# A graph kernel of 16 pipelined graphs: q and k staged in three long loads each, and orders of their own for the first graph and the last two

## The chip, the cores and the metric

The kernel runs on one core of a Trainium2 chip. The metric is the device time of one execution in microseconds (us). Engines: PE (matrix products, with PEld for its weight loads), DVE, ACT, POOL, and SP, which issues nearly all transfers.

## What is computed

The input is x, 16 graphs of 512 nodes with 128 features, and a 512x512 adjacency matrix for each. Four layers follow each other, each with a layernorm and relu ahead of it and its result added to x. Cut to what matters:

```python
h = relu(layernorm(x)); x = x + gcn(h, adj)        # prelu(adj @ (h @ W) + bias)
h = relu(layernorm(x)); x = x + laplacian(h, adj)  # softplus(xn @ W_self + (xn - s_out*adj*s_in @ xn) @ W_neigh)
h = relu(layernorm(x))                             # attention, 8 heads of 16
scores = einsum('bhqd,bhkd->bhqk', q, k) / 4 + log(adj + 1e-6)
x = x + (softmax(scores) @ v) @ Wo.T + bo
h = relu(layernorm(x))                             # convolution and message passing into a GRU cell
x_conv = relu(bn2(conv17(relu(bn1(conv1(h))))) + h)
s = h @ w_se.T + b_se; A = exp(-|s_i - s_j|^2) * adj
x_nmp = A @ relu(h @ w_msg.T + b_msg)
r, z = sigmoid(gi_r + gh_r), sigmoid(gi_z + gh_z)  # gi from [x_conv, x_nmp], gh from h
x = x + (1 - z) * tanh(gi_n + r * gh_n) + z * h
```

## The kernel before

A software pipeline of five stages goes over the graphs. `pipeline()` (L126) calls an engine's `iteration(head, front, att, newest_tail, late)` 20 times; call i, a **round**, has graph i as head (load of x, first layernorm), i-1 as front (the first two layers, and q, k, v), i-2 as att (attention), i-3 as newest_tail and i-4 as late (output projection, convolution, message passing, GRU). So in round 17 the last graph, 15, is in attention, no graph is in the front, and its tail follows in rounds 18 and 19. Each engine walks 100 slots in each round. Two tables, `SLOT` and `STEPS`, give the slot of each step (`due()` for steps in pieces); a tail's steps have slots 0 to 199, those from 100 on done as late. So the order of the instructions on each engine is written by these numbers, the same for every graph, and engines meet by semaphores.

**Attention.** q and k go through DRAM so that heads come to lie along the free axis. Each is split into three bf16 parts that add up to float32 accuracy (`q_part`, `k_part`, from `p_f`; the product with `minus_b`, L1112 for q and L1116 for k, leaves what is left over for the next part: the "rests"). A score is one matmul with 96 rows, six products of a part of q with a part of k, each 16 rows high. The row blocks of the staged tiles `q_st` and `k_st` are filled by SP:

```python
Q_PARTS = [0, 0, 1, 0, 2, 1]
K_PARTS = [0, 1, 0, 2, 0, 1]
for s, part in enumerate(Q_PARTS):
    sp.dma_start(q_st[HD * s:HD * s + HD, front.par, :, :],
                 q_dram[front.par, part].rearrange("(h d) n -> d h n", d=HD)
```

PE computes scores a first time for the row maxima: 16 pairs into `p_max` (L997, slots `max`), each reduced by DVE (L599, `take`). The maxima are turned, split and sent to three more rows of q_st. Then 16 pairs of scores again into `p_exp` (L1005, `scores`), exponentials on ACT (L832, `exp`), the product with the adjacency on DVE (L623, `probs`), and the product with v into `p_out` (L1018, `use`, 4 matmuls each). The first max pair of a graph waits for all staging loads of its q and k (`s_qst`, `s_kst`).

**Front.** `seq` (L1067) and the aggregation `agg` (L1075, 16 matmuls of a group each, four groups) are the first layer; `uv` (L1086) and `lap` (L1094) the second; L1107 and L1108 make q and k, L1121 makes v.

**Tail.** PE turns the attention output (L989, `ident,o_T`), later the normalized y, projects it (L1137), adds up x3 on DVE, and after a layernorm turns it for `conv1` (L1146) and `emb` (L1149). The convolution has 17 taps of three matmuls (L1156 to L1158, into `p_conv`); beside them stand the distances (L1166, L1173), whose exponentials POOL multiplies by the mask (L549), and the message product (L1181, `near,msg`, 4 row blocks into `p_out`, copied by ACT to `nmp_T`). The gates of the GRU are L1188, each six matmuls from `t_hT`, `nmp_T` and `xconv_T`: update gate and hidden gate into p_conv or p_out, reset gate into p_out, candidate. `new`, `back` (L989, `ident,h_n`) and `x4` end it; SP writes the output (L444).

**SP's queue** in one round, in order: x of the head (L420), adjacency of the front (L427, waits for the last probabilities of the attention graph whose place it takes), mask of the tail (L434), six rows of maxima (L440) with the output (L444) between, then q to DRAM (L448, after all three parts), k to DRAM (L450), six loads of q (L455), six of k (L460). Each wait holds all behind it.

Of the kernel before, what the change touches and what calls it, by code (L numbers as in the profile page):

```python
# [6 lines left out]
BF16 = mybir.dt.bfloat16  # L7
# [5 lines left out]
P = 128  # L13
# [10 lines left out]
Q_PARTS = [0, 0, 1, 0, 2, 1]  # L24
K_PARTS = [0, 1, 0, 2, 0, 1]
# [49 lines left out]
def due(slot, step):  # L75

    return [k for k, at in enumerate(STEPS[step]) if at == slot]
# [60 lines left out]
def build(nc, x, adj_t, weights, rows, params, conv2, out):  # L138
    ctx = ExitStack()
    with ctx:  # L140
# [110 lines left out]
        q_dram = nc.dram_tensor("q_dram", [2, 3, P, N], BF16).ap()  # L251
        k_dram = nc.dram_tensor("k_dram", [2, 3, P, N], BF16).ap()
# [63 lines left out]
        s_qd = sem("q_written")  # L316
        s_kd = sem("k_written")
# [78 lines left out]
        def _(sp):  # L396
# [18 lines left out]

            def iteration(head, front, att, newest_tail, late):
# [53 lines left out]
        def _(pool):  # L470
# [783 lines left out]
```

## Time and profile before

| | |
|---|---|
| median of 3 runs | 1371.98 us (1367.77 to 1372.86) |
| the profiled execution | 1374.17 us, span of its profile 1372.4 us |
| mean granted clock of PE | 0.953 of full speed |
| busy: PE, DVE, ACT, POOL | 1181.4 us (86%), 1012.6 (74%), 805.1 (59%), 301.8 (22%) |
| the chain that ended last | PE 47%, DVE 35%, ACT 8%, issue 5%, DMA 2%, POOL 2% |
| moved by DMA | 83.76 MB, mean 61 GB/s |

The span runs from the first to the last instruction of the profiled execution. A share of busy time is a mean over the whole span: the first and last rounds, where the pipeline is not full, and the rounds between have different limits. The chain is followed back from the last instruction, at each step to what released it. "issue" is time in which an engine waited for nothing that the profile shows.

### The profile page before, as it was taken

Reading aid. Unit: us, or ns where it says so; the run is one execution under the profiler, and the core shown is the slowest. Engines: PE = TensorE matmul, PEld = TensorE weight load, DVE = VectorE, ACT = ScalarE, POOL = GpSimd, SP = SyncE. Lnnn points to the kernel's source line nnn. Section 1 sums busy time; section 2 is a strip of 40 time slices with the busy share of each in tenths; the row PEclk is TensorE's granted clock in tenths of the full one; section 3 lists DMA queues with packets and bytes.
Section 4 is the critical chain, followed back from the end, with each engine's and each line's share of the span. In section 5 each row is a group of like instructions: output and inputs, shape, how many; then the busy total and the mean of one; then the engine's idle time right before and its main releaser. Section 6 shows DMA issues by size and latency. Waiting matters only on the chain.

```text
span 1372.4 us, 17822 instructions
## 1 busy us (share of the span) xinstructions
PE 1181.4 (86%) x5840; PEld 656.6 (48%) x5840; DVE 1012.6 (74%) x2441; ACT 805.1 (59%) x1553; POOL 301.8 (22%) x342
## 2 busy tenths in 40 slices
PE   2446899898989999898989999898989999898876
PEld 2223364555545464545545453645545453644343
DVE  1337587988979696988879696988879696976741
ACT  2225558484756657584856667584857667572522
POOL 4202031311404031311304031312303031300101
PEclk9667799999999999999999999999999999998989
DMA  4050604224060605123050606033060606041100
GB/s 119 1 107 1 139 1 73 75 43 97 10 138 9 139 9 95 52 52 88 22 127 9 139 9 121 26 57 83 31 117 9 138 9 131 9 64 37 39 8 8
DMA packets 82477, 83.76 MB, mean 61 GB/s; under 512 B 8144, under 2 KB 66000, under 8 KB 82384
## 3 DMA queue, kind: packets, MB, share of 16 engines
q1 hardware_dynamic: 82384, 82.61, 28.3%
q8 instruction: 47, 0.77, 0.2%
q14 instruction: 46, 0.38, 0.1%
HBM read 65.42 MB, written 16.78 MB: 60 GB/s over the span
## 4 chain that ended last, share of the span: by engine, by line
PE 47%; DVE 35%; ACT 8%; issue 5%; DMA 2%; POOL 2%; SPq 1%; POOLq 0%; DVEq 0%; ACTq 0%
DVE maxes L599 13%; PE p_out L1018 7%; PE p_exp L1005 6%; PE p_max L997 4%; PE p_conv L1188 3%; PE p_out L1188 3%; ACT pr L832 3%; PE p_f L1094 3%; PE p_out L1181 3%; DVE f_stat L582 2%; PE p_f L1086 2%; DVE pr L623 2%; PE p_conv L1156 2%; PE p_conv L1157 2%; PE p_conv L1158 2%
## 5 line engine op out<-in xcount | busy, mean ns | idle before, releaser
L599 DVE TENSOR_REDUCE maxes<-p_max 128x1 f32<-128x512 f32 x512 | 326.0, 680 | 127.1 <-PE p_max L997 126.4
L623 DVE SCALAR_TENSOR_TENSOR pr<-adj_T,pr 128x1024 f32<-128x1024 f32 x256 | 302.6, 1218 | 20.3 <-ACT pr L832 20.2
L832 ACT ACTIVATE pr<-p_exp 128x512 f32<-128x512 f32 x512 | 277.6, 596 | 60.7 <-PE p_exp L1005 57.5
L997 PE MATMUL p_max<-k_st,q_st 96*128 96x512 bf16 x512 | 175.0, 398 | 51.6 <-DVE maxes L599 30.6
L1005 PE MATMUL p_exp<-q_st,k_st 99*128 99x512 bf16 x512 | 167.8, 386 | 17.6 <-ACT pr L832 14.8
L1018 PE MATMUL p_out<-pr,vals 128*32 128x512 f32 x1024 | 137.6, 613 | 3.0 <-ACT o_T L848 3.0
L1156 PE MATMUL p_conv<-conv_h,w_conv2h 128*128 128x512 f32 x272 | 131.9, 485 | 3.4 <-DVE conv_l L740 3.4
L997 PEld LDWEIGHTS p_max<-k_st,q_st 96*128 96x128 bf16 x512 | 49.0, 99 | 139.3 <-DVE maxes L599 93.9
L506 POOL TENSOR_SCALAR t_var<-t_mom 128x4 f32<-128x4 f32 x16 | 3.7, 230 | 491.3 <-DVE t_mom L586 491.3
L1005 PEld LDWEIGHTS p_exp<-q_st,k_st 99*128 99x128 bf16 x512 | 45.9, 98 | 134.2 <-ACT pr L832 101.6
L1157 PE MATMUL p_conv<-conv_h,w_conv2l 128*128 128x512 f32 x272 | 108.4, 399 | 0.0
L1158 PE MATMUL p_conv<-conv_l,w_conv2h 128*128 128x512 f32 x272 | 107.8, 396 | 0.0
L506 POOL TENSOR_SCALAR f_var<-f_mom 128x4 f32<-128x4 f32 x64 | 26.4, 413 | 291.7 <-DVE f_mom L586 291.7
L549 POOL TENSOR_TENSOR near<-near,mask_T 128x512 f32<-128x512 f32 x64 | 79.5, 1282 | 35.4 <-ACT near L953 35.4
L824 ACT ACTIVATE f_h<-x,f_shift,f_rstd 128x128 f32<-128x128 f32 x128 | 52.8, 483 | 41.4 <-DVE f_shift L592 41.4
L1075 PE MATMUL p_f<-seq,adj_T 128*128 128x129 f32 x512 | 71.7, 287 | 0.7 <-ACT seq L861 0.7
L1075 PEld LDWEIGHTS p_f<-seq,adj_T 128*128 128x128 f32 x512 | 69.0, 204 | 4.6 <-ACT seq L861 1.7
L1094 PEld LDWEIGHTS p_f<-u_scaled,adj_T 128*128 128x128 f32 x512 | 66.0, 191 | 9.5 <-ACT u_scaled L885 2.4
L1094 PE MATMUL p_f<-u_scaled,adj_T 128*128 128x128 f32 x512 | 67.1, 275 | 1.7 <-ACT u_scaled L885 1.7
L509 POOL TENSOR_TENSOR f_rstd<-f_var,half_pow 128x4 f32<-128x4 f32 x64 | 65.9, 1029 | 10.1 <-POOL f_var L506 2.4
L539 POOL TENSOR_TENSOR x2b<-x,row 128x512 f32<-128x512 f32 x16 | 20.5, 1280 | 202.5 <-DVE x L705 202.5
L1156 PEld LDWEIGHTS p_conv<-conv_h,w_conv2h 128*128 128x128 f32 x272 | 52.3, 192 | 23.0 <-DVE conv_l L740 8.4
(178 smaller groups left out, 2000.2 us busy)
## 6 DMA issues: line engine op xcount, KB each, us to landing
adj_T<-adj_t SPq DMA_DIRECT2D x16, 1024.0 KB, 8.0
mask_T<-adj_t SPq DMA_DIRECT2D x16, 1024.0 KB, 10.5
q_st<-q_dram SPq DMA_DIRECT2D x96, 128.0 KB, 4.8
k_st<-k_dram SPq DMA_DIRECT2D x96, 128.0 KB, 8.0
q_dram<-q_part SPq DMA_DIRECT2D x16, 384.0 KB, 2.6
k_dram<-k_part SPq DMA_DIRECT2D x16, 384.0 KB, 3.1
x_in<-x SPq DMA_DIRECT2D x16, 256.0 KB, 9.2
out<-x SPq DMA_DIRECT2D x16, 256.0 KB, 2.4
```

Source lines behind the costliest of these rows:

```text
L599: dve.tensor_reduce(maxes[:, h, 2 * half + b:2 * half + b + 1], p_max[:, b, :], AX.X, ALU.max).then_inc(s_mx, 1)
L623: dve.scalar_tensor_tensor(out=pr[:, r, :, :], in0=adj_T[:, att.par, t, :].unsqueeze(1).to_broadcast([P, 2, N]), scalar=ADJ_EPS, in1=pr[:, ...
L832: act.activation(pr[:, k % RING, b, :], p_exp[:, b, :], ACT.Exp).then_inc(s_e, 1)
L997: pe.matmul(p_max[:, b, :], q_st[0:SCORE_ROWS, att.par, h, qb * P:qb * P + P], k_st[0:SCORE_ROWS, att.par, h, :], start=True, stop=True).t ...
L1005: pe.matmul(p_exp[:, b, :], k_st[0:SCORE_ROWS + MAX_ROWS, att.par, h, t * P:t * P + P], q_st[0:SCORE_ROWS + MAX_ROWS, att.par, h, :], star ...
L1018: last = pe.matmul(p_out[HW * j:HW * j + HW, :], vals[:, att.par, t, h, :], pr[:, k % RING, b, :], start=(t == 0), stop=(t == NT - 1), ski ...
L1075: last = pe.matmul(p_f4[:, i, 0:D + 1], adj_T[:, front.par, t, i * P:i * P + P], seq[:, t, :], start=(t == 0), stop=(t == NT - 1))
L1094: last = pe.matmul(p_f[:, 0, i * P:i * P + P], adj_T[:, front.par, t, i * P:i * P + P], u_scaled[:, t, :], start=(t == 0), stop=(t == NT - 1))
L1156: pe.matmul(p_conv[:, :], w_conv2h[:, k, :], conv_h[:, k:k + N], start=(k == 0), stop=False)
L1157: pe.matmul(p_conv[:, :], w_conv2l[:, k, :], conv_h[:, k:k + N], start=False, stop=False)
L1158: mm = pe.matmul(p_conv[:, :], w_conv2h[:, k, :], conv_l[:, k:k + N], start=False, stop=(k == TAPS - 1))
L1188: last = pe.matmul(dst, w_gru[:, k, cols * D:cols * D + D], rhs[:, :], start=(n == 0), stop=(n == len(rows_in) - 1))
```

## The change

Two things change. **Orders**: `SLOT` and `STEPS` stay as they are for graphs 1 to 13; graph 0 gets tables `FIRST_*`, graph 14 `NEXT_*`, graph 15 `LAST_*`. Every place that read `SLOT[...]` or `due(slot, step)` now asks by graph. **Staging**: the parts of the six products stand in another order, so that equal parts of q are neighbours and parts of k run 0, 1, 2, then 0, 1, then 0. In DRAM, q and k are laid out with d outside and head inside, so that a row of q_st is 8 KB in one piece. Each part has a write, and a semaphore, of its own. q is loaded in three transfers of 48, 32 and 16 rows, the first two reading one part three and two times; k in three too, of 3, 2 and 1 parts. The six products of a score are the same, added in another order.

```diff
-Q_PARTS = [0, 0, 1, 0, 2, 1]
-K_PARTS = [0, 1, 0, 2, 0, 1]
+Q_PARTS = [0, 0, 0, 1, 1, 2]
+K_PARTS = [0, 1, 2, 0, 1, 0]
+RUNS = [(0, 3), (3, 2), (5, 1)]
...
+NEXT_STEPS = dict(STEPS,
+    max=(0, 1, 3, 6, 16, 27, 27, 35, 41, 43, 45, 47, 49, 52, 55, 60),
...
+def slot_of(graph, step):
+    table = FIRST_SLOT if graph.c == 0 else LAST_SLOT if graph.c == B - 1 else NEXT_SLOT if graph.c == B - 2 else SLOT
+    return table[step]
...
-        q_dram = nc.dram_tensor("q_dram", [2, 3, P, N], BF16).ap()
-        k_dram = nc.dram_tensor("k_dram", [2, 3, P, N], BF16).ap()
+        q_dram = nc.dram_tensor("q_dram", [2, 3, HD, HEADS * N], BF16).ap()
+        k_dram = nc.dram_tensor("k_dram", [2, 3, HD, HEADS * N], BF16).ap()
...
+            def write_part(dram, part):
+                return sp.dma_start(dram.rearrange("d (h n) -> h d n", h=HEADS), part)
...
-                    wait_alone(sp, s_qs, front.count(3, 3), s_passed_sp)
-                    sp.dma_start(q_dram[front.par].rearrange("a p n -> p a n"), q_part[:, :, :]).then_inc(s_qd, 16)
-                    wait_alone(sp, s_ks, front.count(3, 3), s_passed_sp)
-                    sp.dma_start(k_dram[front.par].rearrange("a p n -> p a n"), k_part[:, :, :]).then_inc(s_kd, 16)
+                    for part in range(3):
+                        wait_alone(sp, s_qs, front.count(3, part + 1), s_passed_sp)
+                        write_part(q_dram[front.par, part], q_part[:, part, :]).then_inc(s_qd[part], 16)
+                        wait_alone(sp, s_ks, front.count(3, part + 1), s_passed_sp)
+                        write_part(k_dram[front.par, part], k_part[:, part, :]).then_inc(s_kd[part], 16)
 
                     wait_alone(sp, s_ep, (front - 2).count(2 * EXPS, 2 * EXPS), s_passed_sp)
-                    wait_alone(sp, s_qd, front.count(16, 16), s_passed_sp)
-                    for s, part in enumerate(Q_PARTS):
-                        sp.dma_start(q_st[HD * s:HD * s + HD, front.par, :, :],
-                                     q_dram[front.par, part].rearrange("(h d) n -> d h n", d=HD)
+                    for run, (first, count) in enumerate(RUNS):
+                        wait_alone(sp, s_qd[run], front.count(16, 16), s_passed_sp)
+                        sp.dma_start(q_st[HD * first:HD * (first + count), front.par, :, :],
+                                     q_dram[front.par, run].unsqueeze(0).to_broadcast([count, HD, HEADS * N])
                                      ).then_inc(s_qst[front.par], 16)
-                    wait_alone(sp, s_kd, front.count(16, 16), s_passed_sp)
-                    for s, part in enumerate(K_PARTS):
-                        sp.dma_start(k_st[HD * s:HD * s + HD, front.par, :, :],
-                                     k_dram[front.par, part].rearrange("(h d) n -> d h n", d=HD)
-                                     ).then_inc(s_kst[front.par], 16)
+                    for part in range(3):
+                        wait_alone(sp, s_kd[part], front.count(16, 16), s_passed_sp)
+                    for first, count in RUNS:
+                        sp.dma_start(k_st[HD * first:HD * (first + count), front.par, :, :],
+                                     k_dram[front.par, 0:count]).then_inc(s_kst[front.par], 16)
```

ACT's waits for the old writes, before it fills `q_part` and `k_part` anew, are now on the semaphore of the part.

**The order, SP's queue, staging of one graph.** SP issues the transfers; shapes are of what is written. Before:

```order
L448 DMA q_dram<-q_part 128x3x512
L450 DMA k_dram<-k_part 128x3x512
L455 DMA q_st<-q_dram 16x8x512 x6
L460 DMA k_st<-k_dram 16x8x512 x6
L420 DMA x_in<-x 128x4x128
L427 DMA adj_T<-adj_t 128x4x512
```

With the change, from the last two of the six writes on (L507 is `write_part`, L549 and L555 the loads):

```order
L507 DMA q_dram<-q_part 8x16x512
L507 DMA k_dram<-k_part 8x16x512
L549 DMA q_st<-q_dram 48x1x4096
L549 DMA q_st<-q_dram 32x1x4096
L549 DMA q_st<-q_dram 16x4096
L555 DMA k_st<-k_dram 48x4096
L555 DMA k_st<-k_dram 32x4096
L555 DMA k_st<-k_dram 16x4096
L513 DMA x_in<-x 128x4x128
```

Two writes become six, q and k in turn, and twelve loads of 16 rows become six of 48, 32 and 16.

**The order on PE at the start of round 17**: the last uses of graph 14's probabilities, a gate of graph 13, the first scores of graph 15. Before:

```order
L1005 MATMUL p_exp<-q_st,k_st 128x512 x4
L1018 MATMUL p_out<-pr,vals 32x512 x12
L1188 MATMUL p_out<-t_hT,w_gru 128x512
L1188 MATMUL p_out<-nmp_T,w_gru 128x512
L1188 MATMUL p_out<-xconv_T,w_gru 128x512
L997 MATMUL p_max<-k_st,q_st 128x512 x2
L989 MATMUL p_exp<-ident,o_T 128x128 x8
L997 MATMUL p_max<-k_st,q_st 128x512 x2
L1188 MATMUL p_out<-t_hT,w_gru 128x512
```

With the change (L1097 exponent scores, L1110 use, L1280 gates, L1089 max scores, L1081 turns):

```order
L1097 MATMUL p_exp<-q_st,k_st 128x512 x2
L1110 MATMUL p_out<-pr,vals 32x512 x12
L1089 MATMUL p_max<-k_st,q_st 128x512 x2
L1280 MATMUL p_out<-t_hT,w_gru 128x512
L1280 MATMUL p_out<-nmp_T,w_gru 128x512
L1280 MATMUL p_out<-xconv_T,w_gru 128x512
L1089 MATMUL p_max<-k_st,q_st 128x512 x2
L1081 MATMUL p_exp<-ident,o_T 128x128 x8
L1089 MATMUL p_max<-k_st,q_st 128x512 x2
```

The first pair of max scores moved ahead of the reset gate, the second ahead of the turn of the attention output.

**The order on PE in the last tail**, graph 15, after the last distance pair. Before:

```order
L1158 MATMUL p_conv<-conv_l,w_conv2h 128x512
L1181 MATMUL p_out<-near,msg 128x512 x4
L1156 MATMUL p_conv<-conv_h,w_conv2h 128x512
L1157 MATMUL p_conv<-conv_h,w_conv2l 128x512
L1158 MATMUL p_conv<-conv_l,w_conv2h 128x512
...
L1158 MATMUL p_conv<-conv_l,w_conv2h 128x512
L1188 MATMUL p_conv<-t_hT,w_gru 128x512
L1188 MATMUL p_conv<-nmp_T,w_gru 128x512
L1188 MATMUL p_conv<-xconv_T,w_gru 128x512
L1188 MATMUL p_out<-t_hT,w_gru 128x512
L1188 MATMUL p_out<-nmp_T,w_gru 128x512
L1188 MATMUL p_out<-xconv_T,w_gru 128x512
L1188 MATMUL p_out<-t_hT,w_gru 128x512
```

With the change (L1250 tap, L1273 message product, L1280 gates):

```order
L1250 MATMUL p_conv<-conv_l,w_conv2h 128x512
L1273 MATMUL p_out<-near,msg 128x512 x4
L1280 MATMUL p_out<-t_hT,w_gru 128x512
L1280 MATMUL p_out<-nmp_T,w_gru 128x512
L1280 MATMUL p_out<-xconv_T,w_gru 128x512
L1280 MATMUL p_conv<-t_hT,w_gru 128x512
L1280 MATMUL p_conv<-nmp_T,w_gru 128x512
L1280 MATMUL p_conv<-xconv_T,w_gru 128x512
L1280 MATMUL p_out<-t_hT,w_gru 128x512
L1280 MATMUL p_conv<-nmp_T,w_gru 128x512
```

The message product moved from among the taps (seven stood behind it) to behind the last of them, and the gate into p_out, the reset gate, ahead of the one into p_conv.

## Rows read from the trace of the kernel before

**Rows 1.** Windows: stretch, length, PE, PEld, DVE, ACT, POOL busy us; clock, DMA share, GB/s
```profile
86.00:163.00 77.00, 55.02 (x238) 25.19 (x238) 51.14 (x106) 39.38 (x77) 11.21 (x14) 0.77 0.26 46
163.00:241.30 78.30, 72.96 (x355) 42.18 (x355) 59.42 (x146) 48.36 (x95) 18.16 (x20) 0.92 0.30 63
241.30:1238.50 997.20, 922.65 (x4742) 516.79 (x4743) 817.51 (x1967) 649.26 (x1257) 234.21 (x258) 1.00 0.31 66
1238.50:1309.20 70.70, 60.42 (x251) 27.47 (x251) 52.44 (x104) 29.48 (x53) 6.20 (x6) 0.88 0.08 29
1309.20:1372.40 63.20, 42.94 (x143) 25.09 (x143) 15.83 (x52) 15.80 (x26) 6.21 (x6) 0.85 0.03 9
```

**Rows 2.** Timeline of SP's queue at the end of round 14: start, us, engine, line, operation
```profile
1068.08 0.38 SPq L448 DMA_DIRECT2D q_dram<-q_part  x1
1070.06 0.36 SPq L450 DMA_DIRECT2D k_dram<-k_part  x1
1070.72 2.81 SPq L455 DMA_DIRECT2D q_st<-q_dram  x6
1073.65 2.73 SPq L460 DMA_DIRECT2D k_st<-k_dram  x6
```

**Rows 3.** The tiles k_st, then q_st, same place: issue to landing
```profile
DMA to landing us min/median/max: 6.7/8.1/9.2
...
DMA to landing us min/median/max: 3.6/5.0/6.3
```

**Rows 4.** Timeline of PE at the start of round 15
```profile
1085.22 0.59 PE L997 MATMUL p_max<-k_st,q_st 96*128 96x512 bf16 x2
```

**Rows 5.** Waits of PE, over rounds 4 to 16, then before round 3
```profile
PE p_max L997 <- issue: 3.9, 8, 1.2
...
PE p_max L997 <- issue: 2.9, 1, 2.9
```

**Rows 6.** DMA in 1074:1083 (loads of q and k), then in 1086:1088 (adjacency)
```profile
DMA packets 1290, 1.17 MB, mean 130 GB/s; under 512 B 144, under 2 KB 1290, under 8 KB 1290
...
DMA packets 416, 0.82 MB, mean 410 GB/s; under 512 B 16, under 2 KB 16, under 8 KB 416
```

**Rows 7.** Timeline of PE at the end of round 16
```profile
1222.24 0.39 PE L1116 MATMUL p_f<-k_part,minus_b 128*128 128x512 bf16 x1
...
1226.10 1.06 PE L1018 MATMUL p_out<-pr,vals 128*32 128x512 f32 x8 [0.19 <-ACT o_T L848]
...
1231.72 3.13 PE L1018 MATMUL p_out<-pr,vals 128*32 128x512 f32 x24
1235.64 1.10 PE L1188 MATMUL p_out<-t_hT,w_gru 128*128 128x512 f32 x2 [0.79 <-ACT o_T L848]
...
1238.46 0.59 PE L997 MATMUL p_max<-k_st,q_st 96*128 96x512 bf16 x2
```

**Rows 8.** The chain that ended last: 0:92, then 86:166
```profile
70.76 2.54 DMA q_dram<-q_part
...
78.50 7.35 DMA k_st<-k_dram
...
90.03 1.71 PE p_f L1067 x8
```

**Rows 9.** Timeline of the last tail
```profile
1316.23 0.60 PE L989 MATMUL p_exp<-ident,y 128*128 128x128 f32 x4
...
1340.73 0.60 PE L1173 MATMUL p_exp<-dr_T,dl_T 128*128 128x512 bf16 x2 [0.43 <-ACT dr_T L946]
...
1342.78 0.59 PE L1173 MATMUL p_exp<-dr_T,dl_T 128*128 128x512 bf16 x2 [0.76 <-ACT near L953]
...
1343.91 4.42 PE L1181 MATMUL p_out<-near,msg 128*128 128x512 f32 x8
...
1353.22 0.75 DVE L787 SCALAR_TENSOR_TENSOR xconv_T<-p_conv,bn_scale,t_hT 128x512 f32<-128x512 f32 x1 [18.10 <-PE p_conv L1158]
...
1354.87 1.10 PE L1188 MATMUL p_conv<-t_hT,w_gru 128*128 128x512 f32 x2 [1.69 <-ACT xconv_T L960]
```

More of the change, by code:

```diff
@@ new lines @@
+FIRST_STEPS = dict(STEPS,
+    max=(9, 14, 15, 16, 17, 30, 43, 43, 44, 45, 46, 46, 49, 50, 54, 61),
+    take=(0, 17, 17, 19, 20, 26, 36, 39, 42, 46, 49, 50, 50, 56, 56, 59),
+    scores=(45, 52, 53, 57, 59, 63, 64, 72, 75, 77, 86, 87, 91, 95, 98, 99),
+    exp=(52, 61, 61, 67, 69, 70, 71, 75, 76, 78, 82, 84, 90, 91, 99, 99),
+    probs=(52, 56, 60, 61, 76, 77, 80, 97, 97, 99, 99, 99, 99, 99, 99, 99),
+    use=(62, 63, 68, 68, 81, 86, 86, 91, 95, 96, 96, 99, 99, 99, 99, 99),
+    qpart=(79, 80, 89),
+    kpart=(79, 87, 91),
+    qrest=(90, 97),
+    krest=(93, 98),
+    agg=(20, 20, 22, 28),
+    lap=(74, 77, 78, 78),
+    colsum=(0, 20, 39, 52),
+    conv2=(37, 38, 38, 38, 39, 39, 41, 44, 59, 60, 62, 65, 67, 71, 72, 83, 84),
+    near=(47, 53),
+    mask=(60, 64, 65, 72),
+    nmp=(47, 60, 64, 64))
@@ new lines @@
+NEXT_STEPS = dict(STEPS,
+    max=(0, 1, 3, 6, 16, 27, 27, 35, 41, 43, 45, 47, 49, 52, 55, 60),
+    take=(0, 0, 0, 4, 17, 19, 25, 33, 48, 49, 50, 51, 52, 53, 55, 59),
+    scores=(46, 47, 51, 58, 61, 63, 71, 72, 74, 77, 82, 84, 86, 91, 96, 98),
+    exp=(51, 52, 56, 57, 58, 70, 70, 72, 76, 79, 81, 81, 82, 91, 91, 95),
+    probs=(53, 55, 60, 61, 76, 85, 91, 91, 97, 98, 99, 99, 99, 99, 99, 99),
+    use=(68, 68, 70, 70, 78, 80, 84, 85, 94, 94, 98, 98, 99, 99, 99, 99),
+    qpart=(76, 79, 81),
+    kpart=(77, 80, 85),
+    qrest=(76, 83),
+    krest=(82, 84),
+    agg=(18, 19, 21, 23),
+    lap=(49, 50, 54, 57),
+    colsum=(12, 15, 28, 30),
+    conv2=(39, 39, 39, 39, 40, 42, 42, 48, 58, 60, 63, 65, 68, 69, 82, 83, 87),
+    dist=(40, 45),
+    near=(40, 41),
+    mask=(125, 167, 171, 198),
+    nmp=(45, 50, 54, 56))
@@ new lines @@
+LAST_STEPS = dict(STEPS,
+    max=(0, 1, 3, 6, 6, 23, 26, 28, 40, 41, 44, 47, 49, 53, 55, 59),
+    take=(0, 1, 1, 4, 19, 29, 38, 38, 52, 57, 59, 69, 69, 71, 77, 78),
+    scores=(47, 49, 54, 55, 60, 64, 68, 71, 75, 80, 84, 87, 90, 91, 96, 98),
+    exp=(46, 46, 51, 54, 66, 72, 74, 75, 79, 79, 84, 88, 94, 98, 99, 99),
+    probs=(69, 74, 82, 83, 85, 85, 85, 86, 86, 87, 90, 90, 92, 92, 99, 99),
+    use=(68, 68, 74, 74, 78, 79, 84, 86, 92, 93, 96, 97, 98, 99, 99, 99),
+    qpart=(77, 79, 82),
+    kpart=(77, 81, 86),
+    qrest=(75, 86),
+    krest=(83, 89),
+    agg=(16, 17, 19, 26),
+    lap=(49, 52, 53, 58),
+    colsum=(0, 12, 14, 27),
+    conv2=(33, 34, 34, 35, 35, 36, 39, 41, 47, 51, 58, 60, 61, 61, 66, 69, 69),
+    dist=(40, 51),
+    near=(45, 48),
+    mask=(185, 199, 199, 199),
+    nmp=(70, 73, 83, 99))
@@ L862, in iteration @@
                                            ACT.Copy).then_inc(s_seq, 1)
-                        for t in due(slot, "colsum"):
+                        for t in due(slot, "colsum", front):
                             if t == 0:
@@ L946, in iteration @@
                             act.activation(dr_T[:, :], p_exp[:, 1, 0:N // 2].bitcast(BF16), ACT.Copy).then_inc(s_dc, 1)
-                        for half in due(at, "near"):
+                        for half in due(at, "near", tail):
                             act.wait_ge(s_dp, tail.count(2, half + 1))
@@ L1050, in iteration @@
                             exp_scores(att, k)
-                        for k in due(slot, "use"):
+                        for k in due(slot, "use", att):
                             if k == 0:
@@ L1088, in iteration @@
                             last.then_inc(s_uv, 1)
-                        for i in due(slot, "lap"):
+                        for i in due(slot, "lap", front):
                             if i == 0:
@@ L1168, in iteration @@
                             last.then_inc(s_dT, 1)
-                        for half in due(at, "dist"):
+                        for half in due(at, "dist", tail):
                             pe.wait_ge(s_dc, tail.count(1, 1))
```

215 lines of the change are left out of this document (118 added, 97 removed).

## The prediction

> **What bounds the kernel.** I read the times by stretch first, then SP's queue, then the tensor engine around one change of round, then the chain at both ends. A round is one pass of the loop over slots; round r has graph r-2 in attention, r-1 in the front, r-3 and r-4 in the tail. In rounds 4 to 16, thirteen rounds, PE is busy 922.65 of 997.20 us, 93%, at the full granted clock [rows 1]: 76.7 us a round, set by PE's work, not by a wait. The ends differ: round 2 has PE busy 55.0 of 77.0 us, and from the last probabilities used at 1309.2 there are 63.2 us with PE busy 42.9; both show a granted clock below full speed, and the first 86 us are one chain.
>
> The second limit is the staging of q and k. SP writes q at 1068.08 and k at 1070.06, issues six loads of q from 1070.72, six of k from 1073.65 [rows 2]; the last k load lands 9.2 us after its issue [rows 3], at some 1085.1, counting from the last start, 1075.9 (1073.65 + 2.73 less one issue). PE's first score matmul stands at 1085.22, and with no idle time before it [rows 4]. So the landing comes just when PE arrives. Over rounds 4 to 16 PE waited there for 3.9 us in all, longest 1.2; only before round 3 was it 2.9 [rows 5]. Staging that is earlier gains little in the steady rounds; staging that is later is paid in every one. From the k write to the landing are 15.1 us. While these loads run the queue moves 130 GB/s; the adjacency load behind them moves 410 [rows 6].
>
> **Staging, bytes and issues.** Per graph two writes of 384 KB become six of 128 KB, twelve loads become six; q and k stay at 1.57 MB. SP spent 2.81 + 2.73 us on twelve issues, some 0.46 each; now six take 2.8, and four more writes 1.7, all but the last before k's last part is ready. The first q load no longer stands 0.66 behind the last k write but about 0.45 (no wait on the whole q write): 0.2 us earlier. What is queued behind SP's waits on a part is only the staging itself: q's third write waits behind k's second, and x and the adjacency load are issued some 1.9 us earlier where nothing else holds them. ACT's waits on the old writes are a round old and cost nothing, with that round as cover.
>
> What the new loads take no row shows. Bounds: at 410 GB/s the 0.79 MB of k take 1.9 us after a k write that lands 3.1 after its issue, with some 2.0 us of fixed time (3.6 for the first q load less its 1.0 of data): a landing 7 us after the write instead of 15, so 8 us earlier. Downwards, if few DMA engines carry a load, an engine at 410/16 = 25.6 GB/s needs 0.32 us for 8 KB; that end is worked out under the second rival. I take the value of the nearest row, the same tensors on the same queue: 130 GB/s, 12 us for all, landing 0.2 us earlier. In the first graph q's third part is written at 70.76 and the last load lands 7.35 after 78.50 [rows 8]. Now the order of writes lets the first load go at about 72.75 instead of 73.4: **-0.6**. In the steady rounds 0.2 a round, and no more than the waits of rows 5: **-2**.
>
> **Rounds 2 and 3.** Order: seq of graph 1 no longer stands behind three pairs of score matmuls that wait for k, and DVE takes five pairs before graph 1's first sum instead of six. In the chain seq holds 1.71 at 90.03, behind the scores [rows 8]. One reduction pair (1.3) and part of the 1.7 go: **-1.5**. The rest of that chain keeps its steady order. In rounds 0 and 1 graph 0 is alone; of its order only colsum 0 before the turned copy moves, in 1.3 us where ACT waited anyway: 0.
>
> **Rounds 16 and 17.** The first scores of graphs 14 and 15 now stand ahead of the reset gate of graphs 12 and 13 (and of graph 15's first turn), and the last k rest of graph 15 stands nearer the end. In the trace the last rest is at 1222.24, the first score at 1238.46 [rows 7], of which the gate and its wait before it are 1238.46 - 1234.85 = 3.6 (1234.85 is the end of the uses at 1231.72 + 3.13; the gate itself 2.8, the wait 0.8). For graph 15 what stands between now: one tap (three passes of 0.23) 0.7, three pairs of scores 1.4 with one wait of 0.5, one use 1.0, v 0.9 as a use, the update gate 2.7, three uses 3.1: 10.3 us. The landing is 14.9 after the write, and that as much after the rest as in the round shown, so PE stands for 4.6. For graph 14 gate and turn (3.6 + 0.7) leave and one use (1.0) joins: PE arrives 12 us after, stands for 2.5. With the gates queued behind: **+7.1**. What waits there further: ACT's tanh, DVE's products of the candidate, the turned output.
>
> **The last tail.** Graph 14's update gate, 2.7 us, leaves the crowded end of round 17: **-2.8**. It then stands, with reset, candidate and hidden gate, ahead of graph 15's turn of y: from the last use to it PE has three gates at 2.7 and the turn of the attention output, 0.9, so 9.0 us, against 7.0 now (1316.23 less 1309.2 [rows 9], with two gates, that turn and a wait of 0.8). DVE and ACT finish graph 14's state behind it; the x3 sum then comes 0.9 later, the shift behind graph 14's three state products 1.4 later. The taps start **+1.4** late. Then the gain: now the message product waits between its row blocks for POOL's masks and takes 4.42, and seven taps stand behind it; two distance pairs wait 0.43 and 0.76 [rows 9]. Moved behind the taps, with taps covering POOL's masking, the taps end 5.6 earlier, at 1347.6 where DVE took over at 1353.22; the product follows, eight passes at 0.45 (a gate's six take 2.7), 3.6, and its copy, 0.6; the gates can start at 1351.8 instead of 1354.87, 3.1 earlier, and the reset gate, whose result the state chain waits for, has one pair, 0.9, less ahead of it: **-4.0**. If the masks ended behind the taps, half of that would go. Round 17 before that: PE's small waits and the half clock at its start leave room; the new order has eight pairs of scores before conv1 instead of seven. I take **-2**, between +3 and -6, since PE is busy 60.4 of its 70.7.
>
> Sum: -0.6 -2 -1.5 +7.1 -2.8 +1.4 -4.0 -2 = -4.4 on the profiled 1374.17, 1369.8. That execution is 2.2 above the median of the three runs, so **1368 us**, -0.3%. About 0.5%, 6.9 us, is what a measurement of this kernel can tell from no change: the case straddles the boundary on the faster side. Its own range is 1360 to 1376.
>
> **First rival: the loads are fast.** Rows of 8 KB to 48, 32 and 16 partitions go nearer 410 than 130 GB/s; the k loads then land 5 to 8 us earlier. For it: only loads into 16 partitions run at 130, 2 KB rows into 128 run at 410 [rows 6]. Against: the bytes are the same, and no load of few partitions was fast. Then the first graph gains 5.5, the wait before round 3 2.9, the steady waits 3.9 and the adjacency load perhaps 2 more, the +7.1 is 0: -5.5 -1.5 -2.9 -5.9 -2.8 +1.4 -4.0 -2 = -23.2, median **1349**.
> The Trainium skill (SBUF — State Buffer, Door 1: The DMA port swizzle) has partitions 0 to 63 on 8 of 16 ports; half of 410 GB/s would be an estimate of 205 for them, and give most of this gain. By that rule, the trace agrees for 16 partitions, 4 ports, with 130.
>
> **Second rival: slower, the q loads run on few DMA engines.** The source of the q loads is a copy count (3, then 2) ahead of 16 rows, the destination 48 or 32 rows; every transfer in the trace has 16 or 128 as outer size on both sides. Were the load dealt out by the outer size of its source, two engines get 16 + 16 + 1 rows of q and 6 of k, 39 rows of 8 KB: at 0.32 us 12.5 us and 2.0 fixed, a landing as now; but where two engines write into the partitions that now share the 130 GB/s, a row can take twice as long or more, 16 x 0.32 = 5 us later. The worst bound, a row at 130/16 GB/s, is 1 us a row, 26 us later. It decides from a landing 0.3 us later than now. At 2 us later: 14 boundaries x 2 = 28, and some 6 at the first graph and rounds 16 and 17: 1368 + 34, about **1402**. Against it: the idle PE is made up in part by ACT and DVE.
> The Trainium skill states this rule (DMA: Bandwidth & Descriptors, Rules for kernel authors): a leading zero-stride broadcast of c copies confines a DMA to at most c engines. No row here shows it.
>
> **Third rival: the ends give nothing.** A wait as before round 3, 2.9 us, is followed by a granted clock of 0.92 over that round, which is 78.3 us against 76.7 [rows 1]; twice that at rounds 16 and 17 is +3, and without the -2 of round 17 and half the -4.0: **1375**, slower than forecast, within 0.5%.
>
> **Chances.** Forecast 0.38, first rival 0.30, second 0.25, third 0.07. Of the forecast a third falls below -0.5% and a little above it; all of the first is faster; the second slower with few exceptions; worse ends make up the rest. Faster by over 0.5% 0.43, within 0.5% 0.24, slower 0.33. The range 1346 to 1402 takes in the first rival's value and the second's at 2 us; left out are a landing over 2 us late and the faster end of the first.
>
> **What would show it.** In SP's queue of a steady round, the k landing against its write: 14.9 (forecast), 7 to 10 (first), over 15.4 (second), with PE waiting at the first score in every round. PE's idle before the first score of round 17: 4.6, or 0, or more. At the end, message product behind the last tap, and from the last use to the end 60.6 instead of 63.2 us. A steady round other than 76.7 by over 0.5 us makes the forecast wrong.

## The result, and the profile after

The change is slower: 1535.23 us median (1532.73 to 1537.88, 4 runs) against 1369.88 (1365.86 to 1372.86, 4 runs), a ratio of 1.1209 with a 95% interval of 1.1171 to 1.1248. The forecast was 1368, its range ended at 1402. The profiled execution took 1532.73 us with a span of 1530.9, so 158.5 more than before.

Windows of the changed kernel, cut at the same events as [rows 1] (first score of graph 0, 1, 2 and 15, end of PE's work in attention, end; the last cut is at 1475.5, because graph 14's update gate now stands behind the last use, which ends at 1472.7). Columns: stretch, length, busy us of PE, PEld, DVE, ACT and POOL, granted clock of PE, DMA share, GB/s.

```profile
93.20:177.70 84.50, 52.73 (x231) 23.25 (x232) 51.13 (x106) 39.29 (x77) 11.29 (x14) 0.78 0.23 56
177.70:264.00 86.30, 67.43 (x350) 38.45 (x351) 59.52 (x146) 47.54 (x93) 18.34 (x20) 0.92 0.24 55
264.00:1407.00 1143.00, 951.98 (x4742) 534.79 (x4743) 818.63 (x1967) 651.80 (x1257) 233.55 (x258) 0.94 0.23 57
1407.00:1475.50 68.50, 61.60 (x259) 28.93 (x260) 52.27 (x104) 29.86 (x54) 6.25 (x6) 0.90 0.07 22
1475.50:1530.90 55.40, 39.60 (x143) 23.59 (x141) 16.04 (x52) 15.32 (x25) 6.92 (x6) 0.87 0.03 10
```

The thirteen rounds in the middle went from 997.2 to 1143.0 us: **87.9 a round instead of 76.7**, and that alone is 145.8 of the 158.5. Ahead of them 22.7 us are added (264.0 against 241.3), and behind them the kernel is 10.0 us shorter (123.9 against 133.9). PE is busy 951.98 us in the thirteen rounds, 83% instead of 93%. The waits of PE at the first scores (us in total, times, longest; the first scores at both ends of the stretch are counted in), against 3.9 in all in [rows 5]:

```profile
PE p_max L1089 <- issue: 137.1, 14, 14.1
```

Eleven of the fourteen last 8.2 to 9.8 us; those before the first scores of graphs 2, 14 and 15 last 12.8, 12.9 and 14.1.

The same place as [rows 2 to 4], two rounds earlier: SP's queue, then PE, then the chain that ended last, then the landings of the three k loads.

```profile
1027.86 0.58 SPq L507 DMA_DIRECT2D k_dram<-k_part  x1
1028.63 2.01 SPq L549 DMA_DIRECT2D q_st<-q_dram  x3
1030.89 1.25 SPq L555 DMA_DIRECT2D k_st<-k_dram  x3
```

```profile
1041.94 1.02 PE L1280 MATMUL p_out<-xconv_T,w_gru 128*128 128x512 f32 x2
1051.63 1.01 PE L1089 MATMUL p_max<-k_st,q_st 96*128 96x512 bf16 x2 [8.67 <-issue]
```

```profile
1030.28 18.73 DMA q_st<-q_dram
1049.01 2.62 issue
```

```profile
DMA to landing us min/median/max: 6.8/7.6/19.8
```

The three k loads count up one semaphore, so only the last number is the landing of all. PE is through with the gate at 1042.96, 15.1 us after the last write (1027.86), which is where the rows landed before, and then stands 8.67 us. The k loads are issued sooner after the write than in [rows 2] (all six loads in 3.5 us); what is late is a load of q, 18.73 us under way, and everything issued behind it on the same DMA engines. In these rounds the last k load lands 22.9 us after the first q load is issued (1051.5, its start at 1031.7 and 19.8, less 1028.63), against 14.4 before (1085.1 less 1070.72).

A wait costs more than its length. Windows of PE behind it: the first 4.4 us of the round, then the next stretch.

```profile
1051.60:1056.00 4.40, 4.37 (x15) 2.92 (x15) 2.48 (x4) 0.72 (x2) 0.00 (x0) 0.58 0.13 48
1057.00:1065.00 8.00, 7.09 (x52) 5.76 (x51) 7.72 (x20) 3.52 (x9) 0.00 (x0) 1.00 0.00 1
```

PE was idle for 8.67 us and then ran at a granted clock of 0.58 for 4.4 us, so in part at 1.2 GHz, the lower of its two levels. Over the thirteen rounds the mean clock is 0.94 instead of 1.00, and PE is busy for 29.3 us more with the same 4742 products: 2.3 us a round. The other 116.5 of the 145.8 are idle time, 9.0 a round, and together they make the 11.2.

### The profile page after: what moved, and what is told of

It is laid out like the page before. It is cut to its first block, busy times and chain, and to the rows that moved or that the text cites. A ratio compares the mean times of both kernels' runs of the same rounds, so it can differ in the third digit from the quotient of the medians.

```text
span 1530.9 us, 17978 instructions
## 1 busy us (share of the span) xinstructions
PE 1202.2 (79%) x5840; PEld 670.1 (44%) x5840; DVE 1014.9 (66%) x2441; ACT 806.5 (53%) x1553; POOL 302.2 (20%) x342
## 4 chain that ended last, share of the span: by engine, by line
PE 32%; DVE 30%; DMA 21%; issue 6%; ACT 6%; SPq 2%; POOL 2%; DVEq 0%; POOLq 0%; ACTq 0%
DMA q_st<-q_dram 19%; DVE maxes L693 10%; PE p_max L1089 5%; PE p_exp L1097 4%; DVE pr L717 2%; DVE f_stat L676 2%; PE p_out L1280 2%; PE p_f L1178 2%; PE p_f L1186 2%; PE p_out L1110 2%; PE p_out L1273 2%; ACT f_h L918 2%; PE p_conv L1248 2%; PE p_conv L1249 2%; PE p_conv L1250 2%
## 5 line engine op out<-in xcount | busy, mean ns | idle before, releaser
L1089 PE MATMUL p_max<-k_st,q_st 96*128 96x512 bf16 x512 | 184.0, 421 | 202.2 <-issue 151.5
L1097 PE MATMUL p_exp<-q_st,k_st 99*128 99x512 bf16 x512 | 166.4, 386 | 14.1 <-ACT pr L926 11.1
L1089 PEld LDWEIGHTS p_max<-k_st,q_st 96*128 96x128 bf16 x512 | 50.0, 102 | 291.0 <-issue 182.0
L1110 PE MATMUL p_out<-pr,vals 128*32 128x512 f32 x1024 | 140.0, 605 | 3.9 <-ACT o_T L942 3.4
L1250 PE MATMUL p_conv<-conv_l,w_conv2h 128*128 128x512 f32 x272 | 107.1, 394 | 0.0
L1097 PEld LDWEIGHTS p_exp<-q_st,k_st 99*128 99x128 bf16 x512 | 45.8, 98 | 129.3 <-ACT pr L926 94.2
L961 ACT ACTIVATE soft<-adj_T 128x512 bf16<-128x512 f32 x32 | 20.1, 628 | 142.6 <-DMA adj_T<-adj_t 142.6
```

The source lines that it names most:

```text
L1089: pe.matmul(p_max[:, b, :], q_st[0:SCORE_ROWS, att.par, h, qb * P:qb * P + P], k_st[0:SCORE_ROWS, att.par, h, :], start=True, stop=True).t ...
L1097: pe.matmul(p_exp[:, b, :], k_st[0:SCORE_ROWS + MAX_ROWS, att.par, h, t * P:t * P + P], q_st[0:SCORE_ROWS + MAX_ROWS, att.par, h, :], star ...
L1110: last = pe.matmul(p_out[HW * j:HW * j + HW, :], vals[:, att.par, t, h, :], pr[:, k % RING, b, :], start=(t == 0), stop=(t == NT - 1), ski ...
L1250: mm = pe.matmul(p_conv[:, :], w_conv2h[:, k, :], conv_l[:, k:k + N], start=False, stop=(k == TAPS - 1))
```

## The experiments

Five theories on the middle rounds: **A**, the copied q loads run on as many DMA engines as they make copies, 3 and 2; **B**, the new orders stall the engines; **C**, rows of 8 KB into few partitions are slow, however they are dealt out; **D**, the few partitions hold the loads at 130 GB/s as before; **E**, any copied source costs the whole, by its addresses. F to K are theories on single runs, told in the expectations.

**1. Orders alone** (`e1_orders`): the staging of before put back under the new orders.

```diff
-                    for part in range(3):
-                        wait_alone(sp, s_qs, front.count(3, part + 1), s_passed_sp)
-                        write_part(q_dram[front.par, part], q_part[:, part, :]).then_inc(s_qd[part], 16)
...
+                    sp.dma_start(q_dram[front.par].rearrange("a p n -> p a n"), q_part[:, :, :]).then_inc(s_qd, 16)
+                    for s, part in enumerate(Q_PARTS):
+                        sp.dma_start(q_st[HD * s:HD * s + HD, front.par, :, :],
```

> The changed kernel with the staging of the kernel before (two writes, twelve loads of 16 rows, the old order of the parts); the new orders of graphs 0, 14 and 15 stay. Theory A (the 163 us are the q loads, which run on as many DMA engines as they copy their part, 3 and 2): 1355 to 1372, rounds of graphs 1 to 13 76.7 us, from graph 15's first score to the end about 124 instead of 133.9. Theory B (the orders stall the engines behind scores that come too early): over 1450. Theory C (rows of 8 KB into few partitions are slow, however they are dealt out): as A here.

Measured: 1374.78 us, ratio 1.0018 (1.0005 to 1.0032). From graph 3's first score to graph 14's a round is 76.8 us, as in the kernel before over the same graphs. B falls. The size is 2.8 over the upper end of my expectation: the orders by themselves are worth nothing with the old staging.

**2. Staging alone** (`e2_staging`): `slot_of` and `due` return the steady tables for all graphs.

```diff
-    table = FIRST_SLOT if graph.c == 0 else LAST_SLOT if graph.c == B - 1 else NEXT_SLOT if graph.c == B - 2 else SLOT
+    table = SLOT
```

> The changed kernel with the steady order for every graph; only the staging is new. Theory A and C: as slow as the change or a little slower, 1530 to 1550: rounds of 87.5, first score at 93. Theory B: within 1% of 1370.

Measured: 1535.93 us, ratio 1.1195 (1.1172 to 1.1218). The whole loss is in the staging, and with it the orders are worth less than the measurement tells.

**3. No copied source** (`e3_q16`): the same writes, the same DRAM layout, rows of 8 KB, but the 48 rows are three loads and the 32 rows two (PE's wait counts six loads instead of three).

```diff
-                        sp.dma_start(q_st[HD * first:HD * (first + count), front.par, :, :],
-                                     q_dram[front.par, run].unsqueeze(0).to_broadcast([count, HD, HEADS * N])
-                                     ).then_inc(s_qst[front.par], 16)
+                        for c in range(count):
+                            sp.dma_start(q_st[HD * (first + c):HD * (first + c + 1), front.par, :, :],
+                                         q_dram[front.par, run]).then_inc(s_qst[front.par], 16)
```

> The change, but the q loads of 48 and 32 rows are made as three and two loads of 16 rows, so no source has a copy count ahead of its rows; q_dram, the writes, the k loads, rows of 8 KB and the orders stay. Theory A: no stretch with 2 or 3 rows under way, last landing 10 to 12 us after the first q load instead of 20 to 21; rounds at 76.7; 1345 to 1365. Theory C: landing stays near 20, 1500 or more. Theory D (half-way: the few partitions bound it at 130 GB/s as before): landing at 12 us, steady rounds as before, 1360 to 1370.

Measured: 1359.78 us, ratio 0.9912 (0.9895 to 0.9930): **three more issues on SP take 175 us off the change**. C falls. The k loads of a middle round, and the two ends of it on PE:

```profile
L555 SPq DMA_DIRECT2D k_st<-k_dram x3: 303/413/415, 683.0 to 683.8; - x3
...
DMA to landing us min/median/max: 7.7/8.5/9.6
```

```profile
693.39 1.02 PE L1280 MATMUL p_out<-xconv_T,w_gru 128*128 128x512 f32 x2
694.25 0.60 PE L1089 MATMUL p_max<-k_st,q_st 96*128 96x512 bf16 x2
```

The landing is at 693.4, 13.3 us after the first q load (680.08), and PE comes at 694.25 with no wait. A steady round is 76.2 us. The landing is 1.3 us later than the 10 to 12 that A had, and the time 0.2 under D's range; D does not contradict A, as a rate of some 140 GB/s with all engines busy (experiment 9) is the limit that is left once the copies are gone.

**4. The same with the steady order** (`e4_q16_steady`): edits of 2 and 3 together.

> As the run with q loads of 16 rows, but with the steady order for every graph. Theory A: what the new staging is worth by itself once q is dealt to 16 engines: 1355 to 1372, and the difference to the run with the orders is what these are worth, 5 to 12 us. Theory C: over 1500.

Measured: 1362.08 us, ratio 0.9931 (0.9915 to 0.9947). So without the copied loads the staging gains 0.7%. The orders are 2.3 us better on it, not the 5 to 12 that I expected, and the two intervals overlap a little.

**5 and 6. One copied load left.** `e5_keep48` keeps the load of 48 rows as in the change and splits the one of 32, `e6_keep32` the other way round.

```diff
+                        if count == 3:
+                            sp.dma_start(q_st[HD * first:HD * (first + count), front.par, :, :],
+                                         q_dram[front.par, run].unsqueeze(0).to_broadcast([count, HD, HEADS * N])
+                                         ).then_inc(s_qst[front.par], 16)
+                            continue
```

> The change with only one of its two copied loads left: q's 48 rows still come from one part read three times; the 32 rows are two loads of 16. Theory A counts rows of 8 KB on the busiest DMA engine: 16 + 3 + 6 = 25 of them on three engines against 16 + 16 + 1 + 6 = 39 on two in the change. At 0.4 to 0.5 us a row the last k load lands 14 to 16 us after the first q load (20.5 in the change, 12.8 with no copied load), a steady round is 77 to 79 us, in all 1370 to 1400, and the stretch with few rows under way shows three at once. Rival E (any copied source costs the whole, by its address pattern): as slow as the change.

> The change with only q's load of 32 rows copied (one part read twice); the 48 rows are three loads of 16. Theory A: 3 + 16 + 1 + 6 = 26 rows on two engines, landing 14 to 16 us after the first q load, 1370 to 1400, two rows under way at the end. Rival E: near 1535.

Measured: 1470.74 and 1467.60 us, ratios 1.0734 (1.0696 to 1.0772) and 1.0712 (1.0680 to 1.0744). Both are half-way, so E falls: each copied load costs by itself. But the size is missed: the landing came 19 to 20 us after the first q load, not 14 to 16, and a round is 83; the times lie 70 us above the 1370 to 1400 that I expected. My price of 0.4 to 0.5 us a row was a mean of the change. It hides two prices, which the packets of the trace show: 0.7 to 1 us a row while all 16 engines carry rows into few partitions, and 0.3 to 0.65 later. Sixteen late, cheap rows went, and two or three dear ones came, since the split load adds a row on every engine for each of its parts. So A counts the engines rightly, but a count of rows alone does not give the time.

**7. Less traffic beside** (`e9_hold`): the change itself, but x, the adjacency and the mask wait for the landing.

```diff
+                    wait_alone(sp, s_qst[front.par], front.loads() * len(RUNS), s_passed_sp)
+                    wait_alone(sp, s_kst[front.par], front.loads() * len(RUNS), s_passed_sp)
```

> The change itself, copied loads and all, but SP waits for the landing of q and k before it issues x, adjacency and mask. In the change a row of 8 KB took 0.31 us while nothing else ran and 0.5 to 0.65 while the adjacency rows ran beside it. Theory H (the adjacency load takes half of the engines that still carry q rows): about 31 rows behind the first 8 at 0.31 us, landing 17 to 18 us after the first q load instead of 22.4, a round of 82 to 84 instead of 87.5, 1460 to 1490, unless the later adjacency becomes the next wait (then its 6 to 8 us come back and the time is 1520 or more). Rival I (the row time is the engine's own): landing still 22, 1535.

Measured: 1506.67 us, ratio 1.0973 (1.0951 to 1.0994), 28.6 less than the change; landing 20.5 us after the first q load, a round some 85.5. That is outside both ranges (1460 to 1490 for H, 1535 for I): the traffic beside costs about 2 us a round, not 5. What this run gives is a clear view, since nothing else is under way. Windows of one staging (the last three columns are PE's granted clock, DMA share and GB/s):

```profile
669.00:672.00 3.00, 2.37 (x11) 0.73 (x13) 2.42 (x3) 2.59 (x7) 0.00 (x0) 1.00 1.01 178
673.50:678.50 5.00, 4.80 (x22) 1.74 (x16) 0.35 (x1) 1.75 (x3) 0.00 (x0) 1.00 0.20 64
679.50:681.50 2.00, 0.00 (x0) 0.00 (x0) 0.00 (x0) 0.00 (x0) 0.00 (x0) 1.00 0.13 53
682.50:684.00 1.50, 0.00 (x0) 0.00 (x0) 0.00 (x0) 0.00 (x0) 0.00 (x0) 0.50 0.07 27
```

Shares of 1/16 are 0.06, of 2/16 0.13, of 3/16 0.19. First all sixteen engines work, at 178 GB/s; then **three** (0.20, 64 GB/s), then **two** (0.13, 53 GB/s), then one (0.07, 27 GB/s): the 48 rows, the 32 rows, and what is left on the busiest. The last engine by itself moves 27 GB/s, a row of 8 KB in 0.31 us. With run 3 that shows theory A.

**8. Only the first graph's order** (`e8_q16_first`), on loads of 16 rows: `NEXT` and `LAST` tables taken out.

> q loads of 16 rows as in the third run, with the order of the first graph alone; graphs 14 and 15 keep the steady order. With all orders this was 1359.8, with none 1362.1. My -1.5 for the first graph's order: 1360.5 to 1361.5, and the last two graphs' orders are worth 1 or less, because what they gain behind graph 15's first score (about 9 us) they pay in front of it. If the first graph's order gives nothing: 1362.

Measured: 1362.08 us, ratio 0.9934 (0.9912 to 0.9956), the same median as with no order. The first graph's order gives nothing that shows. The last two graphs' orders are worth the 2.3 us between runs 3 and 8, whose intervals overlap. By the traces it is a gain and a loss: from graph 15's first score to the end 124.8 us instead of 134.6, but that score comes 6.3 later (1233.06 against 1226.75).

**9. Six row blocks in DRAM** (`e7_rep96`): part 0 written three times, part 1 twice, for q and k, then one load of 96 rows each.

```diff
+                        for s, of in enumerate(Q_PARTS):
+                            if of == part:
+                                write_part(q_dram[front.par, s], q_part[:, part, :]).then_inc(s_qd[part], 16)
...
+                        sp.dma_start(staged[0:SCORE_ROWS, front.par, :, :], dram[front.par].rearrange("s d n -> (s d) n")
```

> The change with all six row blocks of q and of k written to DRAM in the order of q_st and k_st (twelve writes of 128 KB instead of six), and one load of 96 rows each. Theory F (130 GB/s is what loads into 16 partitions get, and more partitions at once get more): the 96 rows move at over 250 GB/s, landing 6 to 9 us after the first load is issued; steady rounds 76.2 all the same, since PE bounds them, but the waits at the first scores of graphs 0, 1, 14 and 15 (8.6, 4.4, 2.2, 5.7) shrink: 1343 to 1352. Rival G (rows of 8 KB, or the queue, bound it near 150): 1357 to 1365, or more since SP issues more.

Measured: 1358.05 us, ratio 0.9913 (0.9883 to 0.9944). The DMA view while only these loads run, after it for `e3_q16` (the last loads of 16 rows, then 48 and 32):

```profile
DMA packets 149, 1.09 MB, mean 272 GB/s; under 512 B 16, under 2 KB 16, under 8 KB 16
```

```profile
DMA packets 101, 0.43 MB, mean 142 GB/s; under 512 B 50, under 2 KB 50, under 8 KB 50
```

```profile
DMA packets 96, 0.57 MB, mean 191 GB/s; under 512 B 26, under 2 KB 26, under 8 KB 26
```

The same bytes in the same rows move at 142 GB/s into 16 partitions at a time (130 in [rows 6]), at 191 into 48 and 32, at 272 into 96. So theory F holds for the load: it lands 8.6 to 9.9 us after the first issue. For the time it does not: 1358.05 lies outside its 1343 to 1352 and in the range of rival G. The gain is given back ahead of the load, since one load can only start when the last write has landed, about 3 us later, and by six more writes.

**10. q in six row blocks, k as in the change** (`e11_qrep`): nine writes, loads of 48, 32 and 16 rows for both.

```diff
+                        for copy in range(3 - part):
+                            write_part(q_dram[front.par, RUNS[part][0] + copy], q_part[:, part, :]
...
-                                     q_dram[front.par, run].unsqueeze(0).to_broadcast([count, HD, HEADS * N])
+                                     q_dram[front.par, first:first + count]).then_inc(s_qst[front.par], 16)
```

> The change with part 0 of q written three times to DRAM and part 1 twice, so that q is loaded in 48, 32 and 16 rows with no copied source; k as in the change; all orders. Nine writes, six loads. Theory F: loads into more partitions move at 160 to 190 GB/s instead of 131, the landing comes 11 to 12 us after the first q load (12.8 with q in loads of 16), and as the first load need not wait for the last write: 1355 to 1359. Rival G: 1359 to 1362.

Measured: 1354.88 us, ratio 0.9874 (0.9858 to 0.9891), a little better than expected. Landing 11.1 to 12.4 us after the first q load; the wait at graph 15's first score is 4.12 instead of 5.68.

**11. The early scores moved back** (`e10_max4`), on loads of 16 rows with all orders.

```diff
-    max=(0, 1, 3, 6, 16, 27, 27, 35,
+    max=(2, 3, 4, 7, 16, 27, 27, 35,
...
-    take=(0, 0, 0, 4, 17, 19, 25, 33,
+    take=(1, 2, 3, 7, 17, 19, 25, 33,
```

The same in the `LAST` table, where the first five pairs go to 2, 3, 4, 7, 7 and the first four reductions to 1, 2, 3, 7.

> q loads of 16 rows with all orders (1359.8), but the first four pairs of max scores and their reductions of graphs 14 and 15 go back to the steady slots, so that the gate and the turn of the attention output stand ahead of the first pair again. Theory J (the early scores are what the last orders pay): the waits of 2.2 and 5.7 at the first scores shrink to 0 and about 1.2 by the gate and its wait (3.6) and the turn (0.9), 1354 to 1357. Rival K (the time comes back behind, PE being the bound): 1359 to 1361.

Measured: 1354.37 us, ratio 0.9871 (0.9856 to 0.9886), 5.4 less than with the early scores. Theory J holds, K falls. The first score of graph 15 with the early scores (`e3_q16`), then without:

```profile
1233.06 1.01 PE L1089 MATMUL p_max<-k_st,q_st 96*128 96x512 bf16 x2 [5.68 <-issue]
1233.87 1.91 PE L1280 MATMUL p_out<-t_hT,w_gru 128*128 128x512 f32 x2
```

```profile
1227.60 1.10 PE L1280 MATMUL p_out<-t_hT,w_gru 128*128 128x512 f32 x2 [0.79 <-ACT o_T L942]
1228.54 1.02 PE L1280 MATMUL p_out<-nmp_T,w_gru 128*128 128x512 f32 x2
1229.39 1.02 PE L1280 MATMUL p_out<-xconv_T,w_gru 128*128 128x512 f32 x2
1230.25 1.04 PE L1081 MATMUL p_exp<-ident,o_T 128*128 128x128 f32 x8
1232.42 0.59 PE L1089 MATMUL p_max<-k_st,q_st 96*128 96x512 bf16 x2 [1.13 <-issue]
```

The gate and the turn now run while the rows land; 1.13 of the 5.68 is left.

**12. Both** (`e12_qrep_max4`): 10 and 11 together.

> Both of the two runs before: q replicated in DRAM, and the first scores of graphs 14 and 15 back behind the gate. If both theories hold, the waits at the last two first scores are gone: 1351 to 1356, the best of all. If only one holds: 1356 to 1359.

Measured: **1349.71 us** (1347.47 to 1351.67), ratio 0.9837 (0.9822 to 0.9852), better than both kernels. No wait is left at the last two first scores:

```profile
1226.92 1.04 PE L1082 MATMUL p_exp<-ident,o_T 128*128 128x128 f32 x8
1228.02 0.59 PE L1090 MATMUL p_max<-k_st,q_st 96*128 96x512 bf16 x2
```

## Why the prediction was wrong

**The step that failed is the staging**, in its rate and in its rival's price; and a term for the clock was missing.

- *"I take the value of the nearest row, the same tensors on the same queue: 130 GB/s, 12 us for all, landing 0.2 us earlier."* Rows of the trace with an outer size of 16 or 128 on both sides were no measure of a load whose source has an outer size of 3 or 2. That difference stood in the text, as the second rival, at a chance of 0.25. It is what happened.
- In that rival the count was right (two engines with 39 rows of 8 KB) and the price was not. I gave two prices, 12.5 us at 0.32 a row and 26 us later at 1 us a row, and put the rival's time at a landing 2 us late, for which no row spoke; from that comes the range's end at 1402. Measured: some 8 rows at 0.7 to 1 us while all engines carry rows, the rest at 0.3 to 0.65, 39 in all by 22.9 us after the first issue: 8.6 us late against before, counted from the last write (23.7 against 15.1). At that delay my own sum, 14 boundaries x 8.6, gives 120, near the measured 9.0 of added idle time a round.
- What the sum had no term for is the clock behind a wait: 29.3 us of PE's busy time in the thirteen rounds. The third rival had it, from the round behind the 2.9 us wait in [rows 1], and used it only for the ends.

The Trainium skill (DMA: Bandwidth & Descriptors, Rules for kernel authors) confines a DMA with a leading broadcast of c copies to at most c engines. By that rule, the trace agrees: DMA shares of 3/16 and 2/16 above. I had cited it and weighed it below a rate measured on other shapes.

**The first rival** (fast loads) was right in its direction: without copied sources, loads into 48 and 32 partitions ran at 191 GB/s, and from the last write to the landing it took 13.3 to 14.2 us in run 3 and 12.2 to 13.2 in run 10, against 15.1: 1 to 3 us earlier, not 5 to 8. Its landing 7 us after the write had 2.0 us of fixed time, while its own two numbers, 3.6 less 1.0, give 2.6. In run 4, the new staging with the steady order, the thirteen rounds take 990.4 us, 6.8 less than before: more than the 2 of the forecast, and near this rival's 5.9. A later landing would have to be paid, but from here on an earlier one gives nothing, since PE bounds the rounds. In all the staging without copied sources gave 10.9 (1372.97 less 1362.08), where the forecast had 2.6 and this rival 14.3.

Half of 410, the estimate from the Trainium skill (SBUF — State Buffer, Door 1: The DMA port swizzle), was 205 for loads into partitions 0 to 63; 191 was measured, into partitions 0 to 47 and 48 to 79. The prediction says that the trace agrees for 16 partitions, 4 of the 16 ports. That is too much: a quarter of 410 is 102, and the loads ran at 130 before and at 142 in run 3.

**Rounds 2 and 3** (-1.5): missed. With the first graph's order the three rounds from graph 0's first score to graph 3's take 76.1 + 78.5 + 81.9 = 236.5 us in run 1, 231.5 before; on fast staging (runs 8 and 4) 227.1 against 227.9. The step I costed at nothing, that the rest of that chain keeps its place, was not so: round 2 is 2.7 shorter and round 4 is 2.6 longer (runs 8 and 4), and in round 4 graph 0 is in its tail, which has other slots too. Whether it is the tail was not tried, nor why it costs 5 us on the old staging and nothing on the new.

**Rounds 16 and 17** (+7.1, waits of 2.5 and 4.6): right in kind, the second wait 2.1 too short. In run 1, which has the staging that the sum assumed, the waits are 2.50 and 6.68. The time has to be read over both rounds, because the reset gate of graph 13, 2.8 us, stood ahead of graph 15's first score and now stands behind it. From graph 13's first score to the last use run 1 takes 227.5 us instead of 224.0: +3.5, where my terms (+7.1 - 2.8 - 2) give +2.3.

```profile
1241.79 3.40 PE L1111 MATMUL p_out<-pr,vals 128*32 128x512 f32 x24
1251.87 1.01 PE L1090 MATMUL p_max<-k_st,q_st 96*128 96x512 bf16 x2 [6.68 <-issue]
```

**Round 17** (-2.8 - 2): to see these two terms alone, take the two runs that have no copied loads and no long wait there. From graph 13's first score to the last use run 4 (steady order) takes 224.7 us, and run 11 (new order, the gate ahead of the first score) 220.7 with a wait of 1.13 still in it: -4.0, or -5.1 without the wait, for my -4.8.

**The last tail** (+1.4, then -4.0): the changed kernel shows it, since no staging is left behind graph 15's first score. Rows of the last tail, against [rows 9]:

```profile
1471.64 1.05 PE L1110 MATMUL p_out<-pr,vals 128*32 128x512 f32 x4 [0.44 <-DVE pr L717]
...
1481.33 0.60 PE L1081 MATMUL p_exp<-ident,y 128*128 128x128 f32 x4
...
1496.68 0.50 PE L1248 MATMUL p_conv<-conv_h,w_conv2h 128*128 128x512 f32 x1 [0.74 <-DVE conv_l L834]
...
1510.00 3.59 PE L1273 MATMUL p_out<-near,msg 128*128 128x512 f32 x8
1514.28 1.13 PE L1280 MATMUL p_out<-t_hT,w_gru 128*128 128x512 f32 x2 [0.69 <-ACT nmp_T L1049]
```

From the end of the last use (1472.7) to the taps it is 24.0 us; before it was 22.6 (1331.83 less 1309.2): +1.4, as forecast. The message product now takes 3.59 (I had 3.6; 4.42 before), with no wait for masks. From the start of the taps to the gates it is 17.6 us instead of 23.0 (1354.87 less 1331.83): -5.4 where I had -3.1. From there to the end it is 16.6 instead of 17.5: -0.9, as forecast. The 2.3 that I lacked are the clock again. The first tap before, then windows at the start of the taps, before and after:

```profile
1331.83 0.80 PE L1156 MATMUL p_conv<-conv_h,w_conv2h 128*128 128x512 f32 x1 [0.52 <-DVE conv_l L740]
```

```profile
1331.80:1336.50 4.70, 4.67 (x11) 3.71 (x12) 3.03 (x24) 0.63 (x1) 0.00 (x0) 0.50 0.00 0
```

```profile
1497.00:1500.00 3.00, 3.00 (x14) 2.45 (x13) 2.69 (x24) 0.64 (x1) 0.00 (x0) 1.00 0.00 0
```

The first taps ran at a granted clock of 0.50 before, 1.2 GHz, and at 1.00 after, 2.4 GHz: 4.7 us of them at half the rate. But this is not the order's doing. The same windows in run 12, which has the new order, and in run 4, which has the old one:

```profile
1313.50:1318.20 4.70, 4.66 (x11) 3.69 (x12) 3.05 (x24) 0.63 (x1) 0.00 (x0) 0.50 0.00 0
```

```profile
1323.30:1328.00 4.70, 4.69 (x20) 3.83 (x21) 3.02 (x24) 0.64 (x1) 0.00 (x0) 1.00 0.00 0
```

With the new order and the low clock the taps and what follows take 20.0 us instead of 17.6 (run 12); with the old order and the high clock 21.0 instead of 23.0 (run 4). At the same clock the order is worth 3.0 (20.0 against 23.0) to 3.4 (17.6 against 21.0), as forecast, and the other 2.3 come or go with the clock at that moment; what decides it was not tried.

**The sum of the orders** on the old staging was -1.8 in my working (without the 2.6 of the staging) and +1.8 by the medians of run 1. By the traces the parts are +5.0 for the first graph's rounds (I had -1.5), +3.5 for rounds 16 and 17 (+2.3) and -5.1 for the last tail (-2.6, the rest being the clock). That the sum of the orders came out within 4 us is in part luck: the clock's 2.3 took back a part of the first graph's miss. The waits behind the +7.1 could be avoided in good part (run 11).

## What to carry to other kernels

Before a transfer is costed by its bytes, write down the outer size of its source and destination and compare it with those that the trace has rates for: a copy count in front of few rows makes a long load a two-engine load. Write the copies out as loads, or store them copied. An access of three parts that lie one behind another is not the same thing: the k loads read 3 and 2 parts too, are issued as 48x4096 and 32x4096, and ran on all sixteen engines in run 3 (191 GB/s). Where PE arrives just as a load lands, price a later landing in every round, and add the lower clock behind each wait. Work that waits for a landing belongs behind everything on its engine that does not.

## What was not expected of the hardware

- The rate of a load rose with the number of partitions it fills: 142 GB/s for 16, 191 for 48 and 32, 272 for 96, in rows of 8 KB with all sixteen engines busy. Before, it was 130 for 16 in rows of 1 KB and 410 for 128 in rows of 2 KB.
- A row of 8 KB took 0.31 us on an engine while only two worked (53 GB/s), and 0.7 to 0.9 us while sixteen did (178 and 142 GB/s, divided by sixteen). While the adjacency load was under way beside few q rows it took up to 0.65 us. Why is open; run 7 shows that it is only part of the price.
- An idle time of 8.67 us of PE was followed by 4.4 us at a granted clock of 0.58.
